# Normalising linear attention on three engines: the numerators are copied by ScalarE and multiplied by GpSimd in groups 0 to 4

### What does this kernel compute?

```python
q_proj, k_proj = elu1(q @ proj), elu1(k @ proj)        # elu1(x) = x+1 if x>0 else exp(x); 16 heads of 8, 32 features
kv    = einsum('bhnf,bhnd->bhfd', k_proj, v)
attn  = einsum('bhnf,bhfd->bhnd', q_proj, kv)          # the numerators
z     = 1.0 / (einsum('bhnf,bhf->bhn', q_proj, k_proj.sum(2)) + 1e-08)   # the denominators
x     = layernorm(x + (attn * z) @ w_out + b_out)      # x: 4 x 1024 x 128
scores = x @ wr + br;  expert = argmax(scores)         # 8 experts
y     = gelu(x @ w1[expert] + b1[expert]) @ w2[expert] + b2[expert]      # 128 -> 512 -> 128
out   = layernorm(x + y)
```

### What was edited?

In groups 0 to 4 the normalisation is regrouped. ScalarE copies the numerators from PSUM to a new SBUF tile `num_sb`, GpSimd multiplies that by the first inverse y, and VectorE makes (dy - 2) in one operation and multiplies in a second. The sign is taken up by a mask of -1 over the numerators' half of the matrix, so groups 5 to 7 multiply by 1.0 and keep their three operations. In the steps of groups 0 to 4 VectorE's normalisation moves behind two feature operations, and TensorE's fourth feature chunk moves ahead of the projection. On GpSimd the product stands first in a step, ahead of the scatters.

```diff
--- before.py
+++ after.py
@@ -100,6 +100,7 @@
         w2_parts = w2_sb[:, :].rearrange("p (e x) -> p e x", e=E)
         b1_rows = sb("b1_rows", [E * FC, P])
         minus_half = sb("minus_half", [P, 6])
+        num_sb = sb("num_sb", [P, 512])
         apart = sb("apart", [P, 408])
         region = sb("region", [P, E])
         region_up = sb("region_up", [P, E])
@@ -247,6 +248,7 @@
         inv_ready = sem("inv_ready")
         newton_ready = sem("newton_ready")
         rden_ready = sem("rden_ready")
+        num_kept = sem("num_kept")
         attnT_ready = sem("attnT_ready")
         out_pre = sem("out_pre")
         res_ready = sem("res_ready")
@@ -355,6 +357,7 @@
 
 
 
+        POOL_GROUPS = G - 3
         GA, GB = 4, 6
         NA, NB = [-((E * (P - 1) - g * GT * P) // P) for g in (GA, GB)]
         assert NA < XS < NB < NT and (NT - XS) * RW <= T * D and (NB - XS) * RW <= 2 * GT * D
@@ -479,7 +482,8 @@
 
             g_.affine_select(out=head_mask[:, :], in_=head_mask[:, :], compare_op=ALU.is_ge, fill=0.0, base=0,
                              pattern=[[-HD, H]], channel_multiplier=1).then_inc(zeroed, 1)
-            g_.memset(block_mask[:, :], 1.0).then_inc(zeroed, 1)
+            g_.memset(block_mask[:, 0:D], -1.0)
+            g_.memset(block_mask[:, D:2 * D], 1.0).then_inc(zeroed, 1)
             g_.memset(before[:, :], 1.0).then_inc(zeroed, 1)
             pool.wait_ge(zeroed, 3)
             g_.affine_select(out=head_mask[:, :], in_=head_mask[:, :], compare_op=ALU.is_ge, fill=0.0, base=HD - 1,
@@ -532,6 +536,11 @@
                 reach(pool, x1_ready, GT * (g - 1))
                 g_.tensor_tensor(rstd[:, par, :], var_eps[:, par, :], minus_half[:, 0:GT], ALU.pow).then_inc(rstd_ready, 1)
 
+            def numerators_times_inverse(g):
+                pool.wait_ge(inv_ready, g + 1)
+                pool.wait_ge(num_kept, g + 1)
+                g_.tensor_tensor(num_sb[:, :], num_sb[:, :], den_inv[:, g % 2, :], ALU.mult).then_inc(rden_ready, 1)
+
             def token_numbers(g):
                 ring = g % XR
                 if g == 0:
@@ -555,6 +564,8 @@
                         keep_apart()
 
             def group_step(s):
+                if 0 <= s - 2 < POOL_GROUPS:
+                    numerators_times_inverse(s - 2)
                 if 0 <= s - 4 < G:
                     scatter(s - 4, range(GT))
                 if 0 <= s - 2 < G:
@@ -759,7 +770,9 @@
                 attend_half(g, 1, den_bank, den_pre)
 
             def numerators(g):
-                reach(pe, attnT_ready, g)
+                if g > POOL_GROUPS:
+                    pe.wait_ge(attnT_ready, g)
+                reach(pe, num_kept, min(g, POOL_GROUPS))
                 attend_half(g, 0, num_bank, attn_pre)
 
             def stay_awake(n, out):
@@ -794,12 +807,14 @@
                     q_chunk(s, 0)
                     q_chunk(s, 1)
                     q_chunk(s, 2)
+                if 0 <= s - 2 < POOL_GROUPS:
+                    q_chunk(s, 3)
                 if 0 <= s - 2 < G:
                     project(s - 2)
                 if 0 <= s - 1 < G:
                     denominators(s - 1)
                     numerators(s - 1)
-                if s < G:
+                if s < G and not 0 <= s - 2 < POOL_GROUPS:
                     q_chunk(s, 3)
                 if 0 <= s - 3 < G:
                     ranks(s - 3)
@@ -958,9 +973,15 @@
             def inverse(g):
                 act.wait_ge(den_pre, g + 1)
                 reach(act, rden_ready, g - 1)
+                reach(act, newton_ready, g - 1)
                 a_.activation(den_inv[:, g % 2, :], den_bank[:, :], ACT.Ln, bias=den_eps[:, :]).then_inc(log_ready, 1)
                 act.wait_ge(log_ready, g + 1)
                 a_.activation(den_inv[:, g % 2, :], den_inv[:, g % 2, :], ACT.Exp, bias=zero[:, :], scale=-1.0).then_inc(inv_ready, 1)
+
+            def keep_numerators(g):
+                act.wait_ge(attn_pre, g + 1)
+                reach(act, attnT_ready, g)
+                a_.copy(num_sb[:, :], num_bank[:, :]).then_inc(num_kept, 1)
 
             def layer_norm(g, tiles=range(GT)):
                 par = g % 2
@@ -980,6 +1001,8 @@
                     layer_norm(s - 3)
                 if 0 <= s - 1 < G:
                     inverse(s - 1)
+                if 0 <= s - 1 < POOL_GROUPS:
+                    keep_numerators(s - 1)
                 if s < G:
                     exp_q(s, 3)
 
@@ -1136,8 +1159,13 @@
                 dve.wait_ge(rden_ready, g + 1)
                 dve.wait_ge(attn_pre, g + 1)
                 reach(dve, out_pre, g - 1)
-                v.scalar_tensor_tensor(attnT[:, g % 2, :], num_bank[:, :], -1.0, newton[:, :],
-                                       ALU.mult, ALU.mult).then_inc(attnT_ready, 1)
+                if g < POOL_GROUPS:
+                    dve.wait_ge(newton_ready, g + 1)
+                    v.scalar_tensor_tensor(attnT[:, g % 2, :], newton[:, :], 2.0, num_sb[:, :],
+                                           ALU.subtract, ALU.mult).then_inc(attnT_ready, 1)
+                else:
+                    v.scalar_tensor_tensor(attnT[:, g % 2, :], num_bank[:, :], 1.0, newton[:, :],
+                                           ALU.mult, ALU.mult).then_inc(attnT_ready, 1)
 
             def add_x(g):
                 dve.wait_ge(out_pre, g + 1)
@@ -1235,13 +1263,8 @@
                     newton_first(s - 2)
                 if s > 3:
                     rows(s - 4)
-                if attn:
-                    newton_second(s - 2)
                 if route:
                     scale_scores(s - 3)
-                if attn:
-                    normalise(s - 2)
-                if route:
                     shift_of(s - 3)
                 if s:
                     q_features(s - 1, 3)
@@ -1249,6 +1272,8 @@
                     bias_scores(s - 3)
                 if s:
                     q_features(s, 0)
+                if attn:
+                    normalise(s - 2)
                 if route:
                     best_score(s - 3)
                 if s:
```

### What does the profiler show before the change?

One profiled execution on the slowest core, in us unless ns is written; L12 is line 12 of the kernel. 1 busy time (PEld: TensorE's weight loads), 2 busy tenths in 40 slices (PEclk: granted clock), 3 DMA queues, 4 the chain that ended last, 5 costly groups with the idle time before them and its releaser, 6 DMA issues.

```text
span 210.9 us, 6070 instructions
## 1 busy us (share of the span) xinstructions
PE 193.2 (92%) x1691; PEld 153.0 (73%) x1698; DVE 161.5 (77%) x628; ACT 145.8 (69%) x379; POOL 128.8 (61%) x175
## 2 busy tenths in 40 slices
PE   7998999999999999999998898989999999999900
PEld 2587888888776455655462498979999899999900
DVE  2467778777775699999999968878998776787551
ACT  3377888887766758778875667968666666666730
POOL 8513234251559610666774669789989765468875
PEclk9999999999999999999999999999999999999985
DMA  4799999999999000011013766568678697872010
GB/s 108 205 357 409 401 404 399 400 395 401 356 299 239 0 0 3 15 39 51 26 43 87 215 189 205 148 201 228 188 208 225 197 238 222 213 205 82 29 37 7
DMA packets 28417, 40.46 MB, mean 192 GB/s; under 512 B 3497, under 2 KB 18126, under 8 KB 28384
## 3 DMA queue, kind: packets, MB, share of 16 engines
q1 hardware_dynamic: 26112, 35.80, 53.7%
q0 software_dynamic: 2272, 4.27, 5.9%
HBM read 17.95 MB, written 22.56 MB: 192 GB/s over the span
## 4 chain that ended last, share of the span: by engine, by line
PE 60%; DVE 12%; issue 8%; DMA 6%; POOL 5%; SPq 4%; ACT 3%; DVEq 0%; ACTq 0%
PE pair L319 18%; PE pair L825 13%; PE pair L838 8%; PE bank L672 6%; POOL out_dram L580 4%; DMA xs<-sorted_rows 3%; PE bank L838 3%; DMA x_all<-sorted_rows 2%; PE pair L642 2%; PE pair L818 2%; SPq L428 2%; SPq L311 2%; PE bank L652 2%; DVE qfeat L1118 2%; PE bank L752 1%
## 5 line engine op out<-in xcount | busy, mean ns | idle before, releaser
L1001 ACT ACTIVATE qfeat<-pair,w_sb 128x128 f32<-128x128 f32 x156 | 44.7, 368 | 21.3 <-PE pair L825 20.4
L825 PE MATMUL pair<-xsT,w_slot 128*128 128x128 f32 x312 | 41.6, 277 | 0.5
L552 POOL DMA_INDIRECT sorted_rows<-x,dest x32 | 32.3, 1009 | 13.1 <-DVE dest L1229 6.1
L825 PEld LDWEIGHTS pair<-xsT,w_slot 128*128 128x128 f32 x312 | 37.8, 192 | 1.7 <-issue 1.7
L591 POOL TENSOR_TENSOR ksum<-kfeat 128x512 f32<-128x512 f32 x12 | 16.3, 1356 | 31.5 <-DVE kfeat L1089 31.5
L319 PE MATMUL pair<-wkv_part,xT_all 128*128 128x256 f32 x192 | 34.1, 321 | 1.6 <-ACT vals L924 0.8
L580 POOL DMA_INDIRECT out_dram<-x_all x26 | 25.8, 993 | 12.8 <-DVE x_all L1376 8.5
L319 PEld LDWEIGHTS pair<-wkv_part,xT_all 128*128 128x128 f32 x192 | 28.5, 188 | 5.0 <-issue 4.9
L838 PE MATMUL pair<-w_sb,qfeat 128*128 x232 | 30.8, 276 | 0.6 <-DVE res L1146 0.6
L838 PEld LDWEIGHTS pair<-w_sb,qfeat 128*128 128x128 f32 x232 | 28.2, 192 | 1.0 <-issue 1.0
L319 PE MATMUL pair<-xT_all,wq_part 128*128 128x512 f32 x72 | 24.2, 456 | 0.0
(11 more groups left out here) (203 smaller groups left out, 413.1 us busy)
## 6 DMA issues: line engine op xcount, KB each, us to landing
sorted_rows<-pad_rows SPq DMA_DIRECT2D x11, 1584.0 KB, 21.9
w_slot<-in_L_ffn_w_dram SPq DMA_DIRECT2D x39, 256.0 KB, 3.8
x_all<-in_L_attn_x_dram SPq DMA_DIRECT2D x8, 256.0 KB, 5.2
w_sb<-in_L_ffn_w_dram SPq DMA_DIRECT2D x4, 512.0 KB, 13.8
x_all<-sorted_rows SPq DMA_DIRECT2D x26, 66.0 KB, 2.7
xs<-sorted_rows SPq DMA_DIRECT2D x13, 66.0 KB, 2.9
w_sb<-in_L_ffn_b_dram SPq DMA_DIRECT2D x1, 512.0 KB, 7.1
sorted_rows<-x,dest POOLq DMA_INDIRECT x32, 2.8
```

Source lines behind the costliest of these rows:

```text
L552: g_.indirect_dma_start(out=sorted_rows, out_offset=bass.IndirectOffsetOnAxis(ap=dest[:, ring, i:i + 1], axis=0), in_=x1[:, ring, i, :], i ...
L825: last = mm(h_bank[t % 2][:, k * P:(k + 1) * P], w1_slot[:, t % WB, k * P:(k + 1) * P], xsT[:, t % 2, :], start=True, stop=True)
L1001: a_.activation(hT[:, t % 2, k * P:(k + 1) * P], h_bank[t % 2][:, k * P:(k + 1) * P], ACT.Gelu, bias=w2_sb[:, bass.ds(w_at[t] + (FF + D + ...
```

### What were the times without the change?

| | before |
|---|---|
| time, median of 3 runs | 212.3 us (212.03 to 212.56) |
| the profiled execution's own time | 212.63 us |
| span in the profile | 210.9 us |
| busy share of the span: PE / DVE / ACT / POOL | 92% / 77% / 69% / 61% |
| granted TensorE clock, mean | 0.985 |

### What was expected?

The prediction took GpSimd's queue as the bound: three periods +0.4 us each (+1.2 us), group 1 perhaps winning 0.3, group 4's rstd 0.9 us late. It carried +0.8 us through: 212.3 + 0.8 = 213.1 us, range 212.2 to 213.9.

### Faster or slower?

Change in run time: +1.6%.

The changed kernel took 215.32 us (median, 214.19 to 216.23) where the kernel before took 211.86 us beside it. The ratio is 1.0162, interval 1.0134 to 1.0191: 3.4 us slower. That is the side that was forecast, and outside the range. The ratios differ by up to 0.3% from the quotients of the medians.

A forecast was written before the change was run, and what follows sets the result against it.

The forecast's parts named there:

- No operation of VectorE gets longer: Query groups 1 to 4: VectorE's operations were taken to keep their lengths beside GpSimd's new product; no time was added for this.
- VectorE did save what was said: Query groups: without the second operation on the denominators (0.61 us), VectorE's scaling would start some 0.2 us earlier in a period.
- Group 1, which was to win 0.3 us: Query group 1, which has no scatters: the lighter VectorE may shorten the period by 0.3 us.
- GpSimd's queue needs 7.6 us and sets the period: Three periods with scatters: GpSimd needs about 7.6 us where the period is 7.2, so VectorE waits; +1.2 us in all.
- The delay lies on the path and is carried through: From group 4's rstd, 0.9 us late, to the loads of sorted rows: under 0.8 us of slack, +0.8 us carried through.
- ScalarE has the room for the copy: ScalarE, each period of the changed groups: one added copy of 512 columns fits, with no time added.

### Why the direction was right and the time 2.2 us short

**The main cause.** The changed kernel took 215.3 us for 211.9, and 2.8 of the 3.4 us come from GpSimd's product reading SBUF while VectorE has an operation with both inputs in SBUF next in its queue. That operation, the shift of 4 columns, took 1.25 us instead of 0.15 in each of four periods (a period is one step of the query stage, from one `rstd` on GpSimd to the next) and ended with the product. With the product replaced by a memset of the same 1.26 us that reads nothing, all else as in the changed kernel, the shift took 0.15 us and the kernel 212.7 us, beside 212.2 for the kernel before (ratio 1.0032 for 1.0162). With the product alone added to the kernel before, its result unused, the kernel took 216.1 us.

**The rule behind it.** In the traces VectorE's operation with two SBUF inputs took 1.25 us beside the product and 0.15 us beside the memset, and a feature operation with one input in PSUM took its usual 0.68 us when it lay inside a product. The Trainium skill, page "SBUF — State Buffer", section "SBUF: two separate sides", has a rule for this: VectorE and GpSimd share a pair of ports under an exclusive lock, and an operation of VectorE with two SBUF inputs is shut out while a GpSimd operation that reads SBUF holds it. The section "Who interferes with whom" adds that a GpSimd instruction which only writes does not contend. The traces agree with both for the product and the memset. They do not agree that the pair is held for the whole of every such operation: `rstd` reads 4 columns of SBUF and lasts 1.04 us, and in the kernel before VectorE's second operation on the denominators, with two SBUF inputs, started 0.71 us into it and took 0.69 us, not longer than its 0.67 to 0.69 us elsewhere.

**No operation of VectorE gets longer: the prediction put this term at nothing and gave no reason, and this is the step that failed.** The prediction asked how long each engine would be busy and never which operations would run side by side. VectorE did save what was said, 0.2 to 0.3 us in a period: with the product cut to 8 columns the periods were 6.94 to 7.09 us where they had been 7.19 to 7.37. It then lost 1.10 us in the shift, in each of four periods. Group 1, which was to win 0.3 us, went from 7.37 to 8.04 us, with GpSimd idle for over 5 us of it.

The profile before had a warning. In its key stage this pair of rows stands, a GpSimd sum of 128x512 and a VectorE minimum of as many columns:

```profile
59.56 1.27 POOL L591 TENSOR_TENSOR ksum<-kfeat 128x512 f32<-128x512 f32 x1 [1.70 <-DVE kfeat L1089]
59.57 1.54 DVE L1080 TENSOR_SCALAR qexp<-qexp 128x512 f32<-128x512 f32 x1
```

The same minimum takes 0.42 us at its shortest and 0.56 us in the median. It has one input in SBUF and not two, so it isn't the same pairing as in the query stage, and no run tested it, but the excess of 1.12 us over the shortest is close to the 1.10 us of the shift. Whoever asks for minimum, median and maximum of VectorE's groups finds this row, and it raises the question of what GpSimd does beside it.

**GpSimd's queue needs 7.6 us and sets the period, +0.4 us in three periods: the mechanism exists, its size was too large, and it wasn't the bound.** The product took 1.27 us, not the 1.36 of the sums it was taken from. With a memset of that length in its place GpSimd had no idle time and the periods were 7.41 to 7.57 us, +0.2 to 0.35 instead of +0.4; the whole kernel took 212.7 us, close to the 213.1 that was forecast. So the prediction priced the queue about rightly, and its direction would have held on the queue alone, but by a fifth of what was measured. In the changed kernel GpSimd still waited 0.34 us for VectorE in a period of 8.05 us. From the 8-column product over the memset to the full product the ratio went from 0.9964 over 1.0032 to 1.0162: of about 4.2 us between the first and the last, the queue makes 1.4 and the hold-up 2.8, each uncertain by some tenths of a us to 1 us.

**The delay lies on the path and is carried through: right.** `rstd` of group 4 came 3.27 us later, the first load of sorted rows 3.37 us later, and the span ended 3.2 us later. A gain may carry less far: with a product of 8 columns instead of 512 the first loads came 0.97 us earlier and the span ended 0.3 us earlier in the profiled executions, one of each kernel; the medians were 211.6 and 212.1 us, so this stays open.

**ScalarE has the room for the copy: right.** With the copy, the new order and the two VectorE operations kept and the product cut to 8 columns the kernel was no slower than before.

**Why keeping the two apart didn't help.** With the shift moved behind two feature operations the kernel took 216.6 us. In one of four periods the stall passed to the scaling (1.38 us for 32 columns), which began 0.07 us ahead of the product. In the other periods the scaling, 0.03 to 0.07 us ahead, took 0.19 us; what decides within those 0.1 us wasn't tried. In two of them GpSimd was held instead: its first scatter, beside VectorE's last multiplication, took 1.72 and 1.57 us. With the product waiting for the shift no stall of 1.1 us was left on VectorE (only the bias of the scores took 0.2 us more), and the kernel still took 215.5 us: the product, later by 0.36 us, pushed the scatter beside that multiplication, which has both inputs in SBUF, and the scatter took 1.50 us instead of 1.05. With the multiplication reading PSUM the scatter took 1.07 us, the period 7.86 us instead of 8.27, and the kernel 214.0 us.

### What carries over to other kernels?

Before work moves to GpSimd, list what VectorE has next to it in the timeline and where each operand lies: an operation with both inputs in SBUF, however small, can cost the full length of a GpSimd product of 512 columns that reads SBUF, while one with an input in PSUM cost nothing extra here. Look first at a small operation that stands right behind its producer on GpSimd, as the next GpSimd operation starts at the same moment: the two that were caught for over 1 us, the shift and the scaling, both stand there. To tell such a stall from a queue that is merely full, put a memset of the same length in the place of the suspected operation: here that was 212.7 against 215.3 us.

### What did the runs show of the hardware?

- The hold-up works in both directions. GpSimd's indirect scatter took 1.50 us instead of 1.07 when it started beside a VectorE multiplication of 512 columns with both inputs in SBUF, and 1.07 us when that multiplication, of the same length, had one input in PSUM. That the scatter reads its row numbers from SBUF is a possible reason; it wasn't tried. The Trainium skill, page "SBUF — State Buffer", section "Who interferes with whom", infers for `tensor_tensor` that an operation of VectorE on two SBUF tensors leaves the making of DMA descriptors on GpSimd alone; for the indirect scatter here, beside a `scalar_tensor_tensor`, the measurement says otherwise.
- Who starts first matters, and a long GpSimd operation need not hold VectorE to its end. `rstd`, of 4 columns, took 1.39 us when it started 0.20 us into such a VectorE operation (with the product waiting for the shift), and its usual 1.04 us when the VectorE operation started 0.71 us into it (in the kernel before); that operation wasn't held either. That `rstd` reads its few columns only at its start would fit; it wasn't tried.
- A GpSimd memset of 128x1392 (1.26 us), which only writes SBUF, held up none of VectorE's operations with two SBUF inputs: 0.15 and 0.19 us beside it.
- A stall shows as busy time of the operation that waits: in the profile the shift has 1.25 us "busy" and no idle time before it, and the view of waits has no row for it. Only the duration against that of the kernel before gives it away.
